# Keys of a narrow-headed cross-attention: projected and split once a batch, then put into 32-row slots by 0/1 matmuls in one block per unit of four heads

### What is the reference?

```python
q = (x @ Wq + bq).reshape(B, N, 16, 8)      # layer 1: no biases, and a key mask
k = (ctx @ Wk + bk).reshape(B, M, 16, 8)    # M = 1601
v = (ctx @ Wv + bv).reshape(B, M, 16, 8)
attn = softmax(einsum('bnhd,bmhd->bhnm', q, k) / sqrt(8))
out = einsum('bhnm,bmhd->bnhd', attn, v)
x = layernorm(x + project(out))             # layer 7: a two-layer MLP in place of Wo
```

### What does the change do?

- Keys are projected once a batch, to 128 rows, not once a unit to 128 slot rows (`kp` is now four chunks of about 400 keys a batch, with weights 128 wide). ScalarE rounds them into `k_high`, VectorE writes the rest into `k_low`.
- A new step `sp` puts them into a unit's slots: for each of four chunks two fp32r matmuls over all 128 rows with 0/1 weights (`turn_k`, from the table `ts`), high and low; in layer 1 a third one puts the mask row in. ScalarE copies each chunk into `ks` and adds the ones row as a bias (`kb`). VectorE has no part in it.
- The order: inside the 14 halves only `av`, `mx` and `sc` are left. Behind them comes a block: one `pop`, the late half of `kp` (g = 2), the four `sp` of unit i + 2, `mr`, `qp` of unit i + 2, `mq`, then `vx` (g = 0), or `xt`, the mask and the first half of `kp` (g = 1).
- The bf16 identity matmul ahead of `mx` is gone, and `mx` is spread over 14 halves.
- The steps beside `mx` take single banks of 3 to 6 in turn (pool E).
- Tiles are shared anew: `qbd`, `hq` and `cmr` lend room to the tables and the mask rows, so that GpSimd clears `qbd` again after layer 1 and after layer 7 (`q_zeros`), VectorE casts the tables at the start of each of the two layers (`tables`), and w1 and w7 grow by 769 and 641 columns.

```diff
 CH = [0, 400, 800, 1199]
 CHN = 402
+KC, KW = [0, 400, 800, 1199], [400, 400, 399, 402]
...
-    add(q=512, k=512, v=128, o=128, qv=4, lo=2, tail=1, seln=128, seld=128)
+    add(q=512, k=128, v=128, o=128, qv=4, lo=2, tail=1, ts=1024, kb=1, tm=128, seln=128, seld=128)
...
-    at_half = [2, 1, 1, 2, 1, 1, 2, 1, 1, 2, 1, 1]
-
-    def keys(i, j):
+    at_half = [1, 1, 1, 2, 1, 1, 1, 1, 1, 2, 1, 1, 1, 1]
+
+    def keys(b, j0, n):
+        for j in range(j0, j0 + n):
+            if b < NB:
+                p.go("kp", L, b, j)
+
+    def spread(i):
+        for j in range(4):
+            if i < 16:
+                p.go("sp", *units[i], j)
+
+    def queries(i):
...
+    p.go("tables", L)
     p.go("ctx", L, 0)
     p.go("ctx", L, 1)
     p.go("xt", L, 0)
+    mask(0)
+    keys(0, 0, 4)
     for i in range(2):
-        for j in range(4):
-            keys(i, j)
-        p.go("qp", *units[i])
-    for j in range(4):
-        p.go("vx", L, 0, j)
+        spread(i)
+        queries(i)
+    values(0)
     todo = list(chunks)
     most(0, 16)
     p.go("mr", *units[0])
...
-            if half % 3 == 2:
-                keys(i + 2, half // 3)
-            if half == 7 and g == 1 and b < 3:
-                p.go("xt", L, b + 1)
-            if half == 12 and i + 2 < 16:
-                p.go("qp", *units[i + 2])
-            if g == 3 and b < 3 and half in (3, 6, 9, 12):
-                p.go("vx", L, b + 1, half // 3 - 1)
-            if half < 12:
-                most(i + 1, at_half[half])
+            most(i + 1, at_half[half])
             p.go("sc", L, b, g, k, 2 * (half % 2))
             p.go("sc", L, b, g, k, 2 * (half % 2) + 1)
-            if half == 12 and i + 1 < 16:
-                p.go("mr", *units[i + 1])
-            if half == 13 and i + 1 < 16:
-                p.go("mq", *units[i + 1])
-            if half % 2 == 1:
-                p.pop()
+        p.pop()
+        if g == 2:
+            keys(b + 1, 2, 2)
+        spread(i + 2)
+        if i + 1 < 16:
+            p.go("mr", *units[i + 1])
+        queries(i + 2)
+        if i + 1 < 16:
+            p.go("mq", *units[i + 1])
+        if g == 0:
+            values(b + 1)
+        if g == 1:
+            if b + 1 < NB:
+                p.go("xt", L, b + 1)
+            mask(b + 1)
+            keys(b + 1, 0, 2)
         if g == 3 and b + 2 < NB:
...
+    p.go("q_zeros", 3)
...
-BANKS.update({n: ("D", 1) for n in ("kp", "qp", "mr", "vx")})
+BANKS.update({n: ("E", 1) for n in ("kp", "sp", "qp", "mr", "vx")})
...
     if n in ("xt", "ov") and a[0] in CROSS or n in ("out1", "w17", "out7"):
-        return "D", 1
+        return "E", 1
...
+        k_high, k_low = ks[3], sb("k_low", NKEY, F32R)
...
+        turn_k = [(qbd[2][:, 256 * g:256 * g + 128], qbd[2][:, 256 * g + 128:256 * g + 256]) for g in range(4)]
+        turn_mask, mask_rows = hq[:, 804:932], [hq[:, 0:CHN], hq[:, CHN:2 * CHN], qbd[1][:, 512:512 + CHN], cmr[:, :]]
...
                 elif n == "kp":
+                    L, b, j = a
+                    T_.wait_ge("w", L)
+                    T_.wait_ge("ctx", L, b)
+                    m = bank(n, *a)
+                    pe.matmul(m[:, 0:KW[j]], W(L, "k", CR), ctxs[b % 2][0:CR, KC[j]:KC[j] + KW[j]], start=True, stop=True).then_inc(
+                        *T_.sig("kp_mm", *a))
+                elif n == "sp":
                     L, b, g, j = a
-                    T_.wait_ge("w", L)
-                    T_.wait_ge("ctx_masked" if L == 1 else "ctx", L, b)
+                    T_.wait_ge("tables", L)
+                    T_.wait_ge("keys_low", L, b, 3)
                     m, s0 = bank(n, *a), CH[j]
-                    pe.matmul(m[:, 0:CHN], W(L, "k", CR)[:, 128 * g:128 * g + 128], ctxs[b % 2][0:CR, s0:s0 + CHN], start=True,
-                              stop=True).then_inc(*T_.sig("kp_mm", *a))
+                    if L == 1:
+                        T_.wait_ge("mask_row", b)
+                        pe.matmul(m[:, 0:CHN], turn_mask, mask_rows[j], start=True, stop=False)
+                    pe.matmul(m[:, 0:CHN], turn_k[g][0], k_high[:, s0:s0 + CHN], start=(L != 1), stop=False)
+                    pe.matmul(m[:, 0:CHN], turn_k[g][1], k_low[:, s0:s0 + CHN], start=False, stop=True).then_inc(
+                        *T_.sig("sp_mm", *a))
...
                     m, s0 = bank(n, *a), CH[j]
-                    if h == 0 or j % 2 == 0:
-                        T_.wait_ge("constants")
-                        pe.matmul(m[:, 0:512].rearrange("p (r n) -> p r n", r=4), identb[:, :],
-                                  identb[:, :].unsqueeze(1).to_broadcast([128, 4, 128]), start=True, stop=True)
                     for i in range(2):
                         row = 32 * (2 * h + i)
...
                 elif n == "kp":
+                    L, b, j = a
+                    S.wait_ge("kp_mm", *a)
+                    if b:
+                        S.wait_ge("sp_mm", L, b - 1, 3, 3)
+                    act.copy(k_high[:, KC[j]:KC[j] + KW[j]], tile_of[(n, *a, 0)][:, 0:KW[j]]).then_inc(*S.sig("keys_high", *a))
+                elif n == "sp":
                     L, b, g, j = a
-                    c = CU.index((L, b, g))
-                    S.wait_ge("kp_mm", *a)
-                    i = 4 * c + j
-                    if i >= 2:
-                        S.wait_ge("keys", *CU[(i - 2) // 4], (i - 2) % 4)
-                    act.copy(hk[i % 2][:, :].bitcast(F32R), tile_of[(n, *a, 0)][:, 0:CHN]).then_inc(*S.sig("keys_high", *a))
+                    c, kk, _ = cross_unit(L, b, g)
+                    S.wait_ge("w", L)
+                    S.wait_ge("sp_mm", *a)
+                    if c >= 3:
+                        S.wait_ge("sc_mm", *CU[c - 3], KPAIRS - 1, 3)
+                    act.activation(kk[:, KC[j]:KC[j] + KW[j]], tile_of[(n, *a, 0)][:, 0:KW[j]], ACT.Identity, bias=W(L, "kb")).then_inc(
+                        *S.sig("keys", *a))
...
-                elif n == "ctx":
-                    L, b = a
+                elif n == "tables":
+                    L, = a
+                    V.wait_ge("w", L)
+                    V.wait_ge("q_zeros", 1)
+                    if L == 7:
+                        V.wait_ge("ss_mm", 3, 3, 3, 1)
+                    o = LAY[L]["ts"][0]
+                    last = dve.tensor_copy(qbd[2][:, :], wslot[L % 2][:, o:o + 1024])
                     if L == 1:
-                        V.wait_ge("ctx", L, b)
-                        V.wait_ge("mask", b)
-                        dve.tensor_scalar(ctxs[b % 2][CD:CD + 1, :], tmp[b][CD:CD + 1, 0:MW].bitcast(U8)[:, 0:NKEY], -1.0, BIG,
-                                          ALU.add, ALU.mult).then_inc(*V.sig("ctx_masked", L, b))
+                        last = dve.tensor_copy(turn_mask, W(L, "tm"))
+                    last.then_inc(*V.sig("tables", L))
+                elif n == "mask":
+                    b, = a
+                    V.wait_ge("mask", b)
+                    if b:
+                        V.wait_ge("sp_mm", 1, b - 1, 3, 3)
+                    for j in range(4):
+                        last = dve.tensor_scalar(mask_rows[j][0:1, :], tmp[b][0:1, 0:MW].bitcast(U8)[:, CH[j]:CH[j] + CHN], -1.0, BIG,
+                                                 ALU.add, ALU.mult)
+                    last.then_inc(*V.sig("mask_row", b))
                 elif n == "kp":
-                    L, b, g, j = a
-                    c, kk, _ = cross_unit(L, b, g)
+                    L, b, j = a
                     V.wait_ge("keys_high", *a)
-                    if c >= 3:
-                        V.wait_ge("sc_mm", *CU[c - 3], KPAIRS - 1, 3)
-                    V.wait_ge("w", L)
-                    s0 = CH[j]
-                    if j:
-                        own()
-                    dve.scalar_tensor_tensor(kk[:, s0:s0 + CHN], hk[(4 * c + j) % 2][:, :], W(L, "lo")[:, 1:2],
-                                             tile_of[(n, *a, 0)][:, 0:CHN], ALU.mult, ALU.add).then_inc(*V.sig("keys", *a))
+                    if b:
+                        V.wait_ge("sp_mm", L, b - 1, 3, 3)
+                    dve.scalar_tensor_tensor(k_low[:, KC[j]:KC[j] + KW[j]], k_high[:, KC[j]:KC[j] + KW[j]].bitcast(F32), -1.0,
+                                             tile_of[(n, *a, 0)][:, 0:KW[j]], ALU.mult, ALU.add).then_inc(*V.sig("keys_low", *a))
...
+                elif n == "q_zeros":
+                    L, = a
+                    for b in range(NB):
+                        G.wait_ge("x", 1 if L == 3 else 7, b)
+                    for q in qbd:
+                        last = pool.memset(q[:, :].bitcast(F32), 0.0)
+                    last.then_inc(*G.sig("q_zeros", L))
...
-                        Y.wait_ge("kp_mm", L, b - 2, 3, 3)
+                        Y.wait_ge("kp_mm", L, b - 2, 3)
...
+        ts = np.zeros((128, 4, 2, 128), f)
+        for h in range(16):
+            for i in range(8):
+                for at in range(3):
```

(9 more changed lines are left out.)

### Where does the old version spend its time?

How to read it: one execution, slowest core, us unless ns; L and a number is a source line. 1 busy time by engine, 2 the same in 40 slices (tenths; PEclk the granted TensorE clock), 3 DMA queues, 4 the chain that set the end, 5 groups by cost and what they waited for, 6 DMA issues and landing times.

```text
span 3659.2 us, 47261 instructions
## 1 busy us (share of the span) xinstructions
PE 3161.6 (86%) x19032; PEld 1861.6 (51%) x19032; DVE 1844.1 (50%) x3766; ACT 1702.5 (47%) x3373; POOL 582.3 (16%) x626
## 2 busy tenths in 40 slices
PE   7999999666776899999899787777769999999998
PEld 4333333543553333333487555555546666666665
DVE  5456553454256445655345565555544444454443
ACT  2456544164343245555354566666623444334343
POOL 0000000000001000000001000000014455455454
PEclk7589775677887558977599898888869999999999
DMA  1000000000000100000000000000010000000000
GB/s 42 7 1 8 1 1 2 11 0 27 14 6 13 43 7 2 7 1 1 31 20 36 1 1 28 1 28 1 11 42 1 1 8 2 8 2 1 1 2 2
DMA packets 6932, 38.81 MB, mean 11 GB/s; under 512 B 789, under 2 KB 3225, under 8 KB 5561
## 3 DMA queue, kind: packets, MB, share of 16 engines
q1 hardware_dynamic: 6712, 35.79, 2.8%
HBM read 35.27 MB, written 0.52 MB: 10 GB/s over the span
## 4 chain that ended last, share of the span: by engine, by line
PE 70%; DVE 16%; ACT 10%; issue 2%; DMA 1%; POOL 1%; SPq 0%; POOLq 0%; DVEq 0%; ACTq 0%
PE heads L873 7%; PE heads L1236 6%; PE banks L835 5%; PE banks L831 4%; PE banks L816 4%; PE banks L1200 4%; PE banks L1225 3%; PE banks L860 3%; PE banks L1216 3%; PE banks L1226 3%; PE banks L1227 3%; ACT qbd L1416 2%; DVE Mx L1891 2%; PE banks L754 2%; PE banks L1015 2%
## 5 line engine op out<-in xcount | busy, mean ns | idle before, releaser
L1320 ACT ACTIVATE P<-banks 128x512 f32<-128x512 f32 (+1 forms) x896 | 458.5, 564 | 470.7 <-PE banks L860 466.0
L1699 DVE TENSOR_REDUCE part<-banks 128x2 f32<-128x804 f32 x512 | 501.5, 994 | 268.0 <-PE banks L835 266.3
L2230 POOL TENSOR_TENSOR tmp<-tmp,P 128x512 f32<-128x512 f32 x320 | 408.4, 1276 | 345.5 <-ACT P L1583 342.6
L2079 DVE TENSOR_REDUCE part<-banks 128x1 f32<-128x402 f32 x512 | 270.5, 571 | 285.6 <-PE banks L1200 285.5
L1583 ACT ACTIVATE P<-banks 128x512 f32<-128x512 f32 x416 | 248.4, 597 | 312.2 <-PE banks L1227 294.6
L2189 POOL TENSOR_SCALAR sm<-sm 128x2 f32<-128x2 f32 x92 | 21.4, 232 | 2244.4 <-DVE sm L1609 2244.1
L873 PE MATMUL heads<-P,V 128*9 128x256 f32 x3328 | 342.0, 493 | 0.0
L835 PE MATMUL banks<-ks 32*128 32x402 f32 x1024 | 288.0, 561 | 9.6 <-DVE On L1722 8.3
L1236 PE MATMUL heads<-P,V 128*64 128x256 f32 x1664 | 260.3, 405 | 0.0
L860 PE MATMUL banks<-ks 32*128 32x256 f32 x1664 | 254.5, 383 | 1.5 <-ACT P L1320 1.5
L835 PEld LDWEIGHTS banks<-ks 32*128 32x128 f32 x1024 | 118.5, 228 | 233.1 <-issue 161.8
(11 more groups left out here) (364 smaller groups left out, 5472.9 us busy)
## 6 DMA issues: line engine op xcount, KB each, us to landing
ctx<-in_ctx SPq DMA_DIRECT2D x16, 612.9 KB
wslot<-in_w SPq DMA_DIRECT2D x4, 2441.0 KB, 8.9
wslot<-in_w SPq DMA_DIRECT2D x2, 2688.0 KB, 9.6
wslot<-in_w SPq DMA_DIRECT2D x1, 2368.5 KB, 8.8
wslot<-in_w SPq DMA_DIRECT2D x1, 1158.0 KB, 5.0
wslot<-in_w SPq DMA_DIRECT2D x1, 1028.5 KB, 4.7
wslot<-in_w SPq DMA_DIRECT2D x2, 448.0 KB, 3.8
wslot<-in_w SPq DMA_DIRECT2D x1, 896.0 KB, 4.8
```

The source lines that it names most:

```text
L1320: act.activation(p_cross(c, k, r)[:, 0:w], tile_of[(n, *a, 0)][:, 0:w], ACT.Exp, scale=C8).then_inc(*S.sig("p", *a))
L1699: dve.tensor_reduce(part[c % 2][:, at:at + 9:8].unsqueeze(2), tile_of[(n, *a, 0)].rearrange("p (i n) -> p i n", i=2)[:, :, 0:CHN], AX.X, A ...
L2230: pool.tensor_tensor(total15(v), first, p_last(v, k), ALU.add).then_inc(*G.sig("sum15", *a))
```

### What were the times without the change?

| | us |
|---|---|
| median of 3 runs (3657.36 to 3694.24) | 3661.68 |
| the profiled execution | 3661.0 |
| its span, first to last instruction | 3659.2 |
| layer 1 from its first `sc` to its last `oc` | 548.8 |
| layer 7, the same | 549.0 |

### What was predicted before the run?

TensorE's stream bounds at either clock. Per layer 111 us from units 1 to 13, 8 from unit 0, 10 from units 14 and 15, 3 at the start: 132, twice 264; 3661 - 264 = 3397, range 3285 to 3590.

### Did it help?

Faster: a run takes 7.6% less time than it did.

| | before | after |
|---|---|---|
| median, us | 3659.52 (3643.92 to 3694.24) | 3397.4 (3357.99 to 3428.95) |
| the profiled execution, us | 3661.0 | 3357.99 |
| its span, us | 3659.2 | 3356.2 |
| mean granted clock over the span | 0.828 | 0.870 |

Four executions stand on each side. The ratio, which leaves slow executions out, is 0.9236, with a 95% interval of 0.9123 to 0.9349: 7.6% less time (the medians of the table give 0.928). The profiled one of after is the fastest of its four, 39 us under the median; the other three ran at mean clocks of 0.843 to 0.858. So the time of this kernel still varies with the clock, and a forecast that meets the median to a microsecond owes the last 20 us to chance.

What follows compares the result with a forecast made beforehand.

Steps and rivals of the forecast that it cites:

- The clock decides the size: Units 1 to 13: block raises the clock at nearly every unit, one in four at half; 449.4 to 338 us a layer.
- The first rival: Clock raised no more often than now, six of thirteen units at half: about 90 us a layer less, 3481; chance 0.29.
- The third rival: Without filler the halves never reach the full clock, all thirteen units at 36 us: about 3664, no change; chance 0.10.
- Units at either clock: A unit of the two cross-attention layers goes from 27.0 to 23 us at full clock, 43.5 to 36 at half.
- Slot matmuls: Eight a unit in layer 7, twelve in layer 1, 0.19 us each: 1.5 and 2.3 us added, twice that at half.
- The new waits at the unit's end: Block's end: about one us exposed at full clock, as much as the 1.36 that goes; nothing at half clock.
- the batch's own last chunk: For g = 2 `sp` waits for its copy and subtraction: 1.3 us once in four units, 0.3 a unit.
- the identity matmuls: Twelve a unit leave TensorE's stream, counted whole: 3.8 us less at full clock, 6.5 at half.
- start and unit 0: Each layer's start gives 3 us; unit 0 stays at half clock, 44.0 to 36, 8 us less.
- where the clock is lost: At some unit ends, above all g = 2 and 3, where no values or projections follow the queries.

Runs made afterwards that it cites:

- the run that came nearest to it: Kernel after with the block at the unit's end broken up and its steps put back into the halves, no identity matmuls: 3674.42 us, ratio 1.0107.
- the last version: Kernel after with `mq` ahead of the queries, no `mx` in half 13, and mask rows moved into half 6 of g = 2: 3298.69 us, ratio 0.9084.

### Why was the prediction right, step by step?

**The clock decides the size: right, and more than was said.** Units 1 to 13 were to take 338 us and took 332.9 and 345.4. That the block does it is shown from four sides: without the block nothing is left (1.0107), the removal of the filler alone gives nothing (1.0094), the block of slots alone gives half (0.9638), and the old filler in a row raises the clock in the old kernel (0.9691), each time within 2.8 us of the row's start. The first rival, the old share of the clock without help by the block, was priced at 3481; the run that came nearest to it took 3674.42. Leaving work out of the halves does not keep the clock as it was, it lowers it, to 0.52 in layer 1. The third rival, no change because the clock goes with the filler, priced at 3664, is what these two runs come to; it needed only the block taken away. The prediction's reason against it, sixteen whole-array matmuls in a row, goes beyond its rows: the earlier trace rows shows eight.

That the median met 3397 is luck. The sum of the terms, 264 us, stands for one execution, and the profiled one gained 303; the median lies 39 us above that one.

The Trainium skill's rule named in the prediction ("TensorE: Matmul & The Clock Gate", Part 1), that activity is what releases the throttle, holds in that the same kernel without filler lost clock, 0.77 to 0.52 in layer 1. But TensorE was busy for 96% of that stretch, so that its busy share doesn't tell the clock here.

**Units at either clock: right.** 23 and 36 were forecast; thirteen units at the full clock take 23.7 on average (21.6 to 25.2), the lowest-clock one 36.8 at 0.54. Slot matmuls: 0.18 for 0.19 at the full clock and 0.33 for 0.38 at half. The new waits at the unit's end are about as large as forecast, 1.0 for the queries (about one us was said) and 1.19 for the 1.3 of the batch's own last chunk. But the longest, up to 1.44, is of `mx` for `mq`, for which the prediction had only the scores wait: the reason is the bank of the transposed maxima.

**A term mis-sized: the identity matmuls.** I took 3.8 us a unit from starts 0.32 apart. Put back, twelve cost 2.7, and four cost 0.8: 0.20 to 0.23 each, while the starts were again 0.32 apart. The distance to the matmul behind holds something that the stream pays without the filler too. At half the clock it is the other way round: unit 1 of layer 1 at 0.50 in both kernels gives 7.1 for the forecast 6.5. The Trainium skill's rule on the back-to-back gap ("TensorE: Matmul & The Clock Gate", "Back-to-back issue gap"), 0.22 us for 512 columns, was the better price at the full clock; at half, the estimate by it, 5.1 us a unit, is further off than the row's 6.5. In the sum the error does not show: of units 1 to 13, the 19 without a long fall took 23.9 us for the forecast 23, and the seven with one 32.1 for 36, as part of each ran at the full clock.

**Terms mis-sized: start and unit 0.** I put the start of a layer at 3 us and it gave 8.6 and 9.1; unit 0 was to stay at half the clock, and in layer 7 it did not (26.3 us for 44.0). The clock is up at the start too, where the block work of two units stands ahead of the sixteen `mx`: 0.71 over the 32.0 us, for 0.58 over the 40.6 of before. Together 23 us more than forecast, in the one profiled execution. The 14.6 us outside the layers, where the instructions are the same but for two clearings and two casts, were not studied.

**A detail that was wrong: where the clock is lost.** I expected g = 2 and 3, the ends without values or projections; those are three of the eight falls. Four lie behind g = 1, an end with a long block: `mq` behind the queries on VectorE holds the bank of the second `kp`, and in layer 1 four mask rows hold the bank of the first `mx`. I had looked at how much matmul work stands at an end, not at which banks the block needs. With `mq` first, no `mx` in the last half and the mask rows moved, these falls went from the profiles, one step after the other, and the first two steps together show in the time (0.9236 to 0.9018). That the waits lose the clock is made likely by this and not shown: 13 ends with a wait of the first `mx` of the same length kept it, and so did the kernel with the filler put back, which has the same waits. What decides between them stays open. The falls behind g = 3 went with the same edits and were not studied by themselves.

### What carries over to other kernels?

Where TensorE's clock has two levels in a trace, price a change at each level and then ask what raises it: the same twelve matmuls gave 3% by standing in a row at the unit's end. Removing work that only seems to fill can cost more than it frees, so that a removal is worth planning together with a place where whole-array work is gathered. Behind such a block, look for the first bank that another engine still holds: seven of the eight falls came right after such a wait, and the unit behind took 2 to 13 us more than the 23.7 of a unit at the full clock. Not every such wait was followed by a fall.

### What did the hardware show that was not expected?

- TensorE was busy for 471.57 of 490.90 us at a mean granted clock of 0.52 (kernel before without its identities), and for 278.26 of 299.10 at 1.00 (the last version). The engine's busy share does not tell the clock.
- A 512-column matmul put into a dense stream at the full clock cost 0.20 to 0.23 us, while the next one started 0.32 us behind it; at half the clock twelve of them gave 7.1 us when they were removed, 0.59 each, with 0.54 from start to start. So the distance in a trace was neither the price nor a bound of it.
- Fp32r matmuls of 402 columns over 128 rows, each with other weights, followed one another at 0.18 us at the full clock and 0.33 at half.
- Seven of 20 waits of 0.6 to 1.4 us at a unit's end were followed by 13 to 34 us at half the clock. With four 512-column matmuls among the first `mx`, in the version with `mq` first, the profiled execution had no fall of that length (0.98 over both stretches).
